# The filler products around the two layer norms and before the cross scores are left out

## The chip, the cores and the metric

One Trainium2 chip, all 8 of its cores. Every core runs the same program on its own share of the data, with no exchange between cores. The metric is device time in microseconds (us) of one execution, which is that of the slowest core.

## The reference, cut to what matters

The reference is one decoder layer in float32, on x of 4 x 512 tokens x 512 and a context of 4 x 64 x 256:

```python
x = layernorm(x + self_attention(x))        # latent attention, 16 heads, RMS norms, rotary keys
x = layernorm(x + cross_attention(x, ctx))  # 16 heads of 32, normalised q and k, 48 + 16 context keys
x = layernorm(x + ffn(x))                   # 6 gated experts (top 6 of 8 gate columns), 2 shared ones
```

`layernorm` takes mean and variance over the 512 columns of a token. The products that the change touches compute nothing of this: their results are never read.

## The kernel before, in words

Each core takes 256 query tokens of one batch element (two tiles of 128, called t = 0 and 1) and all 512 keys. The program has three phases after each other, `attention_phase`, `cross_phase` and `ffn_phase`. Each is a block with one hand-written instruction list per engine, joined by semaphores; at the end of a block all engines meet at a barrier (the rows name it by PEq with line 117 or 1221), and only then does the next block begin. Nearly every float32 product is made of three products of float32r parts (hi by hi, hi by lo, lo by hi), so TensorE (PE) has three products where the mathematics has one.

**End of the self attention.** PE adds the last head's output into the banks Y[0] and Y[1] (line 493). VectorE (DVE) takes the moments of each Y (lines 1084 and 1090), ScalarE (ACT) the square root (871); ACT normalises tile 0 into x1 (874) and DVE tile 1 (1097). PE waits for each tile and turns it, 4 transpositions of 128x128 a tile (line 614). ACT copies the turned tiles into xT_hi (878), DVE computes the rests xT_lo (1110). Before that last step, DVE has four operations on `xbk` in its list (1102). Then comes the barrier. PE's list in this stretch has `fill(LN_FILL)`, 8 products of 128x512, before the transpositions, and `fill(NEXT_FILL)`, 4 such products, after them. Both write the bank QK with a product of weights by themselves (line 602), and nobody waits for them or reads the bank afterwards.

**Beginning of the cross attention.** After the barrier PE projects the queries, `project_q` (lines 1313 and 1319: 4 times one product and 12 more of 128x256), takes the variances (1325), and opens the scores of heads groups d = 0 and 1 (`open_scores`, line 1297). ACT and DVE then make the deviations `xdev` (1483, 1570) on which `end_scores` (1352) waits. PE goes through d = 0 to 3: `open_scores` and `end_scores` for both tiles, after d = 0 also `turn_deviation` (1334). DVE follows with the row maximum and the subtraction (`shift`, lines 1531 and 1535), ACT with the exponential (1460, 1462), DVE with the sums and the scaling (`invert`, 1541, 1543, 1273), POOL (GpSimd) scales the other tile. PE turns the probabilities (`turn_probs`, 1376), ACT and DVE split them (1466, 1548), PE applies them to the values (`attend`) and to the output weights (`output`), both at line 1297. `open_outputs` (1361, 1362) adds x1 and the bias into Y and stands between `turn_probs(0)` and `turn_probs(1)`. Fillers here (line 1367): one product into Y[0] after the two opened scores, one into Y[0] after `turn_deviation`, and `SCORES_FILL`, two, into PT[0] before `turn_probs(0)`. All are 128x512.

**End of the cross attention.** As at the end of the self attention: moments, square root, normalisation (1510 on ACT, 1607 on DVE), transpositions (1304), xT_hi (1514), xT_lo (1612), barrier. PE's list has again 8 fillers before the transpositions and 4 after them (line 1367, into PT[0]).

**Experts.** After the barrier PE makes gate and up products (`gate_up`, 1793, 12 products of 128x256 for each of a and u) and down products (1808). The SyncE queue (SP) loads the raw weights of expert k only after the rests of expert k - 2 have been taken: the load of gate and up of expert 3 stands behind the wait for `dn_lo` of expert 0 (line 1768), and `dn_lo` of expert 0 (DVE, 1692) stands behind ACT's `silu` of both halves of expert 0 (1886) and `split_dn_hi(0)` (1687).

A filler, as written for the self attention:

```python
            def fill(n):
                for _ in range(n):
                    pe.matmul(QK[:, :], wvo_hi[:, 0, 0:P], wvo_hi[:, 0, 0:D], start=True, stop=True)
```

Of the kernel before, what the change touches and what calls it, by code (L numbers as in the profile page):

```python
# [13 lines left out]
P = 128  # L14
B, T, D = 4, 512, 512
# [29 lines left out]
BIASES = 6  # L45


LN_FILL, NEXT_FILL = 8, 4
SCORES_FILL = 2
LOW = 32  # L50
KV_PERIOD = 1
XWQ_PERIOD = 6
# [56 lines left out]
def attention_phase(nc, kept, dram):  # L109
# [7 lines left out]
    with ExitStack() as ctx:  # L117
# [45 lines left out]
        wvo_hi, wvo_lo = m.split("wvo", [P, 2, VO_W])  # L163
# [25 lines left out]
        Y = kept["Y"]  # L189
# [137 lines left out]
        def _(pe):  # L327
# [158 lines left out]
            def output(n):  # L486
                j, o = n // 2, 2 * VD + n % 2 * D
                pe.wait_ge(s["o_lo_kept"], n + 1)
                for t in range(QT):
                    for i, (lhsT, rhs) in enumerate(three(  # L490
                            (o_hi[:, t * P:(t + 1) * P], o_lo[:, t * P:(t + 1) * P]),
                            (wvo_hi[:, j % 2, o:o + D], wvo_lo[:, j % 2, o:o + D]))):
                        mm = pe.matmul(Y[t][:, :], lhsT, rhs, start=False, stop=n == H - 1 and i == 2)
                    mm.then_inc(s["y_done"], 1)
# [27 lines left out]
            def turn_context_keys():  # L522

                pe.wait_ge(s["k_lo_kept"], 2 * PAIRS)
                pe.wait_ge(s["k_scaled"], 3)
                for d in range(DT):
                    mm = pe.transpose(QK[:, d * KEYS:(d + 1) * KEYS], k_sel[0:KEYS, d * P:(d + 1) * P],
                                      ident[0:KEYS, 0:KEYS])
                mm.then_inc(s["turned_k"], 1)
# [16 lines left out]
            def period(n):  # L546
                for t in range(QT):
                    turn(n, t)
                    if n + 1 < H:
                        scores(n + 1, t)  # L550
                    if n == t == 0:
                        k_project(1)
                if n == 0:
                    weigh(0)
                if 0 <= n - 1 - KV_PERIOD < 4:
                    project_ctx(n - 1 - KV_PERIOD)
                if n >= 2:
                    output(n - 2)
                if n:
                    values(n - 1)  # L560
                after_ctx(n)
                if n % 2 == 0 and n // 2 + 2 < PAIRS:
                    q_project(n // 2 + 2)
                if n % 2 == 1 and n // 2 + 2 < PAIRS:
                    k_project(n // 2 + 2)
                if n:
                    weigh(n)
# [28 lines left out]
            early_fill(M, FIRST_FILL)  # L596
            for n in range(H):
                period(n)
            def fill(n):

                for _ in range(n):
                    pe.matmul(QK[:, :], wvo_hi[:, 0, 0:P], wvo_hi[:, 0, 0:D], start=True, stop=True)

            turn_context_keys()
            output(H - 2)
            values(H - 1)
            project_bias()
            output(H - 1)
            fill(LN_FILL)

            for t in range(QT):
                pe.wait_ge(kept[("x1_first", "x1_last")[t]], 1)
                for d in range(DT):
                    mm = pe.transpose(S[t][:, d * P:(d + 1) * P], x1[:, t, d * P:(d + 1) * P], ident[:, :])
                mm.then_inc(s["xT_done"], 1)
            fill(NEXT_FILL)

        @block.scalar
        def _(act):
# [592 lines left out]
def cross_phase(nc, kept, experts, dram):  # L1212
# [8 lines left out]
    with ExitStack() as ctx:  # L1221
        m = Memory(nc, ctx)
        HEADS = P // HD
        wo_hi, wo_lo = m.split("xwo", [P, DT, D])
# [26 lines left out]
        Q, V, SC, Y = m.banks("xQ", 2), m.banks("xV", 2), kept["X"], kept["Y"]  # L1251
        QS, PT, C, X = (Q[0], Q[1], SC[1], Q[0]), Q, V, SC
# [40 lines left out]
        def _(pe):  # L1293
# [7 lines left out]
            def turn_x(t):  # L1301
                pe.wait_ge(kept[("x2_first", "x2_last")[t]], 1)
                for d in range(DT):
                    mm = pe.transpose(X[t][:, d * P:(d + 1) * P], x2[:, t, d * P:(d + 1) * P], ident[:, :])
                mm.then_inc(s["turned_x"], 1)
# [23 lines left out]
            def turn_deviation():  # L1329

                pe.wait_ge(s["set"], 4)
                pe.wait_ge(s["rooted"], 1)
                for t in range(QT):
                    mm = pe.matmul(V[1][:, t * XH:(t + 1) * XH], devT[:, t * P:(t + 1) * P], over_scale[:, :],
                                   start=True, stop=True)
                mm.then_inc(s["turned_dev"], 1)

            def open_scores(d, t):

                if t == 0 and d >= 2:  # L1340

                    pe.wait_ge(s["sub_done"], 2 * (d - 1))

                pe.wait_ge(s["qT_lo"], 3 if d == 1 else d + 1)
                tokens = slice(t * P, (t + 1) * P)
                product(scores_bank(d, t), [((qT_hi[:, d, tokens], qT_lo[:, d, tokens]),
                                             (kb_hi[:, d, :, :].rearrange("p h k -> p (h k)"),
                                              kb_lo[:, d, :, :].rearrange("p h k -> p (h k)")))], open_end=True)

            def end_scores(d, t):  # L1350
                pe.wait_ge(s["rooted"], 3)
                mm = pe.matmul(scores_bank(d, t), dev[:, t * P:(t + 1) * P],
                               bk[:, d, :, :].rearrange("g h k -> g (h k)"), start=False, stop=True)
                if t == QT - 1:
                    mm.then_inc(s["scores_done"], 1)
# [5 lines left out]
                    pe.matmul(Y[t][:, :], ident[:, :], x1[:, t, :], start=True, stop=False)  # L1361
                    pe.matmul(Y[t][:, :], sel[:, QT + BIASES - 2, :], rows[:, :], start=False, stop=False)

            def fill(bank, n):

                for _ in range(n):
                    pe.matmul(bank[:, :], wo_hi[:, 0, 0:P], wo_hi[:, 0, :], start=True, stop=True)

            def turn_probs(d):
                pe.wait_ge(s["first_scaled"], d + 1)  # L1370
                pe.wait_ge(s["last_scaled"], d + 1)
                if d >= 2:
                    pe.wait_ge(s["pT_lo"], d - 1)
                for j in range(2):
                    for t in range(QT):
                        mm = pe.transpose(PT[d % 2][:, j * NQ + t * P:j * NQ + (t + 1) * P],
                                          ex[:, d, t, 2 * j:2 * j + 2, :].rearrange("p h k -> p (h k)"), ident[:, :])
                mm.then_inc(s["turned_p"], 1)
# [12 lines left out]
            def output(d):  # L1391
                if d == 0:
                    pe.wait_ge(s["wo_lo"], 2)
                pe.wait_ge(s["cT_lo"], d + 1)
                for t in range(QT):
                    tokens = slice(t * P, (t + 1) * P)
                    mm = product(Y[t][:, :], [((cT_hi[:, d, tokens], cT_lo[:, d, tokens]),
                                               (wo_hi[:, d, :], wo_lo[:, d, :]))], begun=True, open_end=d < DT - 1)
                    if d == DT - 1:
                        mm.then_inc(s["out_done"], 1)  # L1400
# [13 lines left out]
            pe.wait_ge(kept["xwo_loaded"], 32)  # L1414
            open_scores(0, 0)
            open_scores(1, 0)
            fill(Y[0], 1)
            for d in range(DT):
                for t in range(QT):
                    if d >= 2 or t:  # L1420
                        open_scores(d, t)
                    end_scores(d, t)
                if d == 0:
                    turn_deviation()
                    fill(Y[0], 1)
            fill(PT[0], SCORES_FILL)
            turn_probs(0)
            open_outputs()
            turn_probs(1)
# [7 lines left out]
            attend(3)  # L1437
            output(2)
            output(3)
            fill(PT[0], LN_FILL)  # L1440
            for t in range(QT):
                turn_x(t)
            fill(PT[0], NEXT_FILL)

        @block.scalar
        def _(act):
# [768 lines left out]
```

## Time and profile before

| What | Value |
|---|---|
| Median of 3 runs | 287.12 us (286.62 to 296.75) |
| The profiled execution's own time | 287.24 us |
| Its span on the slowest core (core 7), first to last instruction | 285.4 us |
| Spans of the 8 cores | 278.9 to 285.4 us |
| PE busy on core 7 | 257.3 us, 90% of the span |
| DVE, ACT, POOL busy | 204.3, 166.2, 144.7 us |
| Mean granted TensorE clock per core | 0.965 (core 7) to 0.985 (core 3) of full speed |

The profiled execution is one execution. Its time is 1.8 us more than its longest span (start and end outside the span). Times in rows are us from the first instruction of the core. "PEclk" is the TensorE clock granted by the chip, as a share of 2.4 GHz; its two levels are 1.00 (2.4 GHz) and 0.50 (1.2 GHz), and a value between them is the mean of a stretch that has both. In a timeline row the number in brackets is how long the engine was idle before the row, and behind the arrow stands what released it.

### The profile page before, as it was taken

The page shows a single profiled execution, that of the slowest core. Times are in us where ns is not written, and L with a number is a line of the kernel's source. Part 1 is how long each engine was busy: PE and PEld are TensorE (multiplying, and loading weights), DVE is VectorE, ACT ScalarE, POOL GpSimd, SP SyncE. Part 2 cuts the span into 40 slices and gives each one's busy share as a digit, 9 for nine tenths or more (in the row PEclk, how much of TensorE's full clock was granted, in tenths as well). Part 3 has the DMA queues.
Part 4 walks back from the last instruction along what each step waited for, and adds up shares of the span by engine and source line. Part 5 has one row for each costly group of instructions (what it writes and reads, how often), then busy time and mean ns, then how long its engine had stood idle before and what let it go on. Part 6 is the DMA issues. An engine that isn't in the chain of part 4 may idle for free. (4 is left out here: it accounts for less than half of the span.)

```text
span 285.4 us, 4465 instructions; the slowest of 8 cores (278.9 to 285.4 us)
## 1 busy us (share of the span) xinstructions
PE 257.3 (90%) x1528; PEld 214.7 (75%) x1528; DVE 204.3 (72%) x402; ACT 166.2 (58%) x339; POOL 144.7 (51%) x108
## 2 busy tenths in 40 slices
PE   7999949999799999999996889799889996999992
PEld 7988738677478878788775668586779986999892
DVE  2395696866458798989995484589645989895644
ACT  3388865766357768677869533455637474523342
POOL 3065694382184675957656527443322566653520
PEclk9999997999799999999999999869999997999997
DMA  5991472218017130303000506700024775643001
GB/s 120 310 304 70 100 189 59 98 38 243 26 32 229 55 101 8 106 7 107 0 1 2 147 9 173 272 9 0 2 54 120 199 184 187 227 136 103 0 0 73
DMA packets 15538, 29.27 MB, mean 103 GB/s; under 512 B 2726, under 2 KB 5350, under 8 KB 15516
## 3 DMA queue, kind: packets, MB, share of 16 engines
q1 hardware_dynamic: 15516, 28.99, 34.9%
q8 instruction: 12, 0.20, 0.3%
q14 instruction: 10, 0.08, 0.1%
HBM read 26.95 MB, written 0.52 MB: 96 GB/s over the span
## 5 line engine op out<-in xcount | busy, mean ns | idle before, releaser
L1158 POOL TENSOR_TENSOR wvo_lo<-wvo_raw,wvo_hi 128x1280 fp32r<-128x1280 f32 x8 | 23.5, 2936 | 18.0 <-ACT wvo_hi L714 18.0
L1793 PE MATMUL GU<-xT_hi,gu_hi 128*128 128x256 f32 x112 | 29.3, 292 | 2.7 <-issue 2.2
L725 ACT ACTIVATE X<-X,neg_max 128x512 f32<-128x512 f32 x32 | 21.1, 660 | 15.3 <-DVE neg_max L953 14.8
L1674 POOL TENSOR_TENSOR gu_lo<-gu_raw,gu_hi 128x1536 fp32r<-128x1536 f32 (+1 forms) x8 | 25.4, 3172 | 8.5 <-ACT gu_hi L1664 6.3
L1793 PE MATMUL GU<-xT_hi,gu_lo 128*128 128x256 f32 x112 | 29.0, 289 | 0.0
L970 DVE TENSOR_TENSOR pT_lo<-TR,pT_hi 128x512 fp32r<-128x512 f32 x32 | 21.8, 683 | 9.3 <-ACT pT_hi L732 9.1
L1793 PEld LDWEIGHTS GU<-xT_hi,gu_hi 128*128 128x128 f32 x112 | 22.2, 198 | 3.8 <-issue 2.6
L965 DVE TENSOR_SCALAR probs<-X,inv 128x512 f32<-128x512 f32 x32 | 24.0, 751 | 1.2
L2057 POOL TENSOR_TENSOR fh_lo<-h,fh_hi 128x256 fp32r<-128x256 f32 x12 | 9.3, 772 | 28.7 <-DVE fh_hi L1941 28.7
L953 DVE TENSOR_REDUCE neg_max<-X 128x1 f32<-128x512 f32 x32 | 21.8, 681 | 2.9 <-PE X L441 2.9
L458 PE MATMUL TR<-ident,probs 128*128 128x128 f32 x128 | 20.3, 283 | 2.4 <-DVE probs L965 1.3
L1793 PEld LDWEIGHTS GU<-xT_hi,gu_lo 128*128 128x128 f32 x112 | 22.2, 198 | 0.2
L472 PE MATMUL M<-pT_hi,c_hi 128*128 128x256 f32 x64 | 19.2, 300 | 2.4 <-DVE pT_lo L970 2.4
L242 POOL TENSOR_TENSOR q_lo<-q_rot,q_hi 128x512 fp32r<-128x512 f32 x7 | 9.0, 1280 | 23.2 <-ACT q_hi L691 23.2
L732 ACT ACTIVATE pT_hi<-TR 128x512 fp32r<-128x512 f32 x32 | 18.1, 593 | 4.4 <-PE TR L458 4.3
L458 PEld LDWEIGHTS TR<-ident,probs 128*128 128x128 f32 x128 | 15.6, 145 | 6.4 <-issue 2.5
L1692 DVE TENSOR_TENSOR dn_lo<-dn_raw,dn_hi 128x1024 fp32r<-128x1024 f32 x8 | 17.8, 2225 | 2.8 <-ACT dn_hi L1687 2.6
L1153 POOL TENSOR_TENSOR wqk_lo<-wqk_raw,wqk_hi 128x640 fp32r<-128x640 f32 x8 | 12.5, 1564 | 12.9 <-ACT wqk_hi L721 12.9
L1793 PE MATMUL GU<-xT_lo,gu_hi 128*128 128x256 f32 x112 | 18.4, 287 | 0.0
L472 PE MATMUL M<-pT_lo,c_hi 128*128 128x256 f32 x64 | 18.0, 282 | 0.0
L472 PE MATMUL M<-pT_hi,c_lo 128*128 128x256 f32 x64 | 18.0, 282 | 0.0
L1886 ACT ACTIVATE silu<-GU,bias 128x256 f32<-128x256 f32 x16 | 7.4, 473 | 17.1 <-PE GU L1793 17.1
(408 smaller groups left out, 819.2 us busy)
## 6 DMA issues: line engine op xcount, KB each, us to landing
gu_raw<-in_wgu_dram SPq DMA_DIRECT2D x6, 1024.0 KB, 7.9
wvo_raw<-in_wvo_dram SPq DMA_DIRECT2D x8, 640.0 KB, 5.1
dn_raw<-in_wdn_dram SPq DMA_DIRECT2D x6, 512.0 KB, 5.3
wqk_raw<-in_wqk_dram SPq DMA_DIRECT2D x8, 320.0 KB, 6.8
stage<-in_xwkv_dram SPq DMA_DIRECT2D x2, 1024.0 KB, 7.9
stage<-in_xwq_dram SPq DMA_DIRECT2D x1, 1024.0 KB, 6.9
stage<-in_xwo_dram SPq DMA_DIRECT2D x1, 1024.0 KB, 6.9
gu_raw<-in_wsu_dram SPq DMA_DIRECT2D x2, 512.0 KB, 5.5
```

The source lines that it names most:

```text
L458: mm = pe.transpose(TR[t][:, k * P:(k + 1) * P], probs[:, t, k * P:(k + 1) * P], ident[:, :])
L472: mm = pe.matmul(latent, lhsT, rhs, start=k == 0 and i == 0, stop=k == TT - 1 and i == 2)
L725: act.activation(S[t][:, :], S[t][:, :], ACT.Exp, bias=neg_max[:, n % 2, t:t + 1], scale=1.0, accum_out=total[:, n % 2, t:t + 1]).then_inc ...
L732: act.activation(pT_hi[:, :, t * P:(t + 1) * P], TR[t][:, :].rearrange("p (k q) -> p k q", k=TT), ACT.Copy).then_inc(s["pT_hi_kept"], 1)
L953: dve.tensor_reduce(neg_max[:, n % 2, t:t + 1], S[t][:, :], AX.X, ALU.max, negate=True)\
L965: dve.tensor_scalar(probs[:, t, :], S[t][:, :], inv[:, n % 2, t:t + 1], None, ALU.mult)\
L970: dve.tensor_tensor(pT_lo[:, :, t * P:(t + 1) * P], TR[t][:, :].rearrange("p (k q) -> p k q", k=TT), f32(pT_hi[:, :, t * P:(t + 1) * P]), ...
L1153: pool.tensor_tensor(wqk_lo[:, j % 2, :], wqk_raw[:, j % 2, :], f32(wqk_hi[:, j % 2, :]), ALU.subtract)\
L1158: pool.tensor_tensor(wvo_lo[:, j % 2, :], wvo_raw[:, j % 2, :], f32(wvo_hi[:, j % 2, :]), ALU.subtract)\
L1674: pool.tensor_tensor(gu_lo[:, k % 2, 0:POOL_D, 0:width(k)], gu_raw[:, k % 2, 0:POOL_D, 0:width(k)], f32(gu_hi[:, k % 2, 0:POOL_D, 0:width( ...
L1692: dve.tensor_tensor(dn_lo[:, k % 2, :, :], dn_raw[:, k % 2, :, :], f32(dn_hi[:, k % 2, :, :]), ALU.subtract).then_inc(s["dn_lo"], 1)
L1793: mm = pe.matmul(GU[k % 2 * HT + a][:, u * NQ:(u + 1) * NQ], lhsT, rhs, start=i == 0, stop=i == len(steps) - 1)
```

## The change

All calls of both `fill` functions, the functions themselves and their three constants are taken out. That is 12 products at the end of the self attention, 4 in the scores of the cross attention, and 12 at its end. The fillers of the first stage (`early_fill`) and the warm-up products stay. No wait, no other instruction and no order changes.

```diff
-LN_FILL, NEXT_FILL = 8, 4
-SCORES_FILL = 2
...
-            def fill(n):
-
-                for _ in range(n):
-                    pe.matmul(QK[:, :], wvo_hi[:, 0, 0:P], wvo_hi[:, 0, 0:D], start=True, stop=True)
-
             turn_context_keys()
             output(H - 2)
             values(H - 1)
             project_bias()
             output(H - 1)
-            fill(LN_FILL)
 
             for t in range(QT):
                 pe.wait_ge(kept[("x1_first", "x1_last")[t]], 1)
                 for d in range(DT):
                     mm = pe.transpose(S[t][:, d * P:(d + 1) * P], x1[:, t, d * P:(d + 1) * P], ident[:, :])
                 mm.then_inc(s["xT_done"], 1)
-            fill(NEXT_FILL)
...
-            def fill(bank, n):
-
-                for _ in range(n):
-                    pe.matmul(bank[:, :], wo_hi[:, 0, 0:P], wo_hi[:, 0, :], start=True, stop=True)
-
...
             open_scores(0, 0)
             open_scores(1, 0)
-            fill(Y[0], 1)
             for d in range(DT):
                 for t in range(QT):
                     if d >= 2 or t:
...
                 if d == 0:
                     turn_deviation()
-                    fill(Y[0], 1)
-            fill(PT[0], SCORES_FILL)
             turn_probs(0)
             open_outputs()
             turn_probs(1)
...
             output(2)
             output(3)
-            fill(PT[0], LN_FILL)
             for t in range(QT):
                 turn_x(t)
-            fill(PT[0], NEXT_FILL)
```

## Rows read from the trace of the kernel before

**Rows 1.** The head of the page.

```profile
span 285.4 us, 4465 instructions; the slowest of 8 cores (278.9 to 285.4 us)
```

**Rows 2.** Spans and mean granted clock of the cores, two of eight.

```profile
core 3: 278.9 us, clock 0.985
...
core 7: 285.4 us, clock 0.965
```

**Rows 3.** Timeline of core 7 around the first layer norm.

```profile
164.76 2.00 PE L602 MATMUL QK<-wvo_hi 128*128 128x512 f32 x8
...
167.03 1.09 PE L614 MATMUL X<-ident,x 128*128 128x128 f32 x8 [0.27 <-ACT x L874]
...
167.87 1.17 PE L602 MATMUL QK<-wvo_hi 128*128 128x512 f32 x4
169.06 0.69 DVE L1110 TENSOR_TENSOR xT_lo<-X,xT_hi 128x512 fp32r<-128x512 f32 x1
...
170.08 0.35 PE L1313 MATMUL xQ<-sel,rows 64*128 64x256 f32 x1 [1.04 <-PEq L117]
```

**Rows 4.** Timeline of core 7 around the second layer norm.

```profile
205.97 1.98 PE L1367 MATMUL xQ<-xwo_hi 128*128 128x512 f32 x8
...
208.25 1.09 PE L1304 MATMUL X<-ident,x 128*128 128x128 f32 x8 [0.30 <-ACT x L1510]
...
209.57 0.69 DVE L1612 TENSOR_TENSOR xT_lo<-X,xT_hi 128x512 fp32r<-128x512 f32 x1 [1.00 <-ACT xT_hi L1514]
...
210.73 0.36 PE L1793 MATMUL GU<-xT_hi,gu_hi 128*128 128x256 f32 x1 [0.46 <-PEq L1221]
```

**Rows 5.** Chain of core 7 that ended last: start, length, what (two pieces).

```profile
215.20 2.89 PE GU L1793 x24
...
221.83 8.65 DMA gu_raw<-in_wgu_dram
```

**Rows 6.** Timeline of PE on core 7 in the experts, at both clocks.

```profile
237.78 0.41 PE L1793 MATMUL GU<-xT_hi,gu_hi 128*128 128x256 f32 x1 [2.22 <-issue]
237.99 0.41 PE L1793 MATMUL GU<-xT_hi,gu_lo 128*128 128x256 f32 x1
...
241.51 0.28 PE L1793 MATMUL GU<-xT_hi,gu_hi 128*128 128x256 f32 x1
241.62 0.28 PE L1793 MATMUL GU<-xT_hi,gu_lo 128*128 128x256 f32 x1
```

**Rows 7.** Busy time by stretch, PEclk third from last: core 3, then core 7 twice.

```profile
180.00:193.00 13.00, 12.29 (x62) 9.36 (x62) 11.85 (x34) 7.22 (x24) 4.49 (x9) 0.87 0.01 5
...
180.00:193.00 13.00, 11.15 (x49) 8.87 (x48) 9.48 (x25) 7.21 (x21) 6.06 (x8) 0.74 0.34 115
...
230.00:250.00 20.00, 17.78 (x114) 16.38 (x113) 18.02 (x22) 10.78 (x11) 13.55 (x9) 0.91 0.68 207
```

**Rows 8.** First and last start of two lines on PE: core 3, then core 7.

```profile
L1313 PE MATMUL xQ<-sel,rows x3: 350/381/381, 167.1 to 173.4; 64*128 64x256 f32 x3
...
L1793 PE MATMUL GU<-xT_hi,gu_hi x112: 278/283/384, 206.3 to 266.5; 128*128 128x256 f32 x112
...
L1313 PE MATMUL xQ<-sel,rows x3: 353/381/381, 170.1 to 176.4; 64*128 64x256 f32 x3
...
L1793 PE MATMUL GU<-xT_hi,gu_hi x112: 278/283/420, 210.7 to 273.0; 128*128 128x256 f32 x112
```

**Rows 9.** Timeline of core 7 in the cross scores.

```profile
182.80 0.39 PE L1352 MATMUL X<-xbk,xdev 96*128 96x256 f32 x1 [1.85 <-DVE xdev L1570]
...
184.73 0.80 PE L1367 MATMUL Y<-xwo_hi 128*128 128x512 f32 x1
...
186.63 0.76 DVE L1531 TENSOR_REDUCE mx<-X 128x8 f32<-128x384 f32 x2 [1.07 <-PE X L1352]
...
189.98 0.71 PE L1367 MATMUL xQ<-xwo_hi 128*128 128x512 f32 x2
...
195.15 0.69 DVE L1548 TENSOR_TENSOR xpT_lo<-xQ,xpT_hi 128x512 fp32r<-128x512 f32 x1 [0.29 <-ACT xpT_hi L1466]
```

## The prediction, made before the changed kernel ran

> **What bounds the kernel now.** I read the head of the page first, then the cores, then the chain that ended last, and then the timeline at the three places of the change. The span is 285.4 us [rows 1], and its execution took 287.24 us, so 1.8 us lie outside the span; the median of the runs is 287.12 us, 0.1 us below. The cores do the same work, yet they range from 278.9 to 285.4 us, and the longest span goes with the lowest mean clock, the shortest with the highest [rows 2]. So the first thing to see is that TensorE's clock takes part in who is slowest. The second is the chain: from 210.7 us on it runs through PE's gate and up products of expert 0, by way of ACT and DVE to the weight load of expert 3 that starts at 221.83 us, and after it through PE again [rows 5]. What PE loses just behind the second norm, the load of expert 3 loses too. The third is the two norms. There PE is idle apart from fillers and transpositions: from the fillers' start at 164.76 to 170.08 us, and from 205.97 to 210.73 us [rows 3, 4]. What ends these stretches is the barrier, and before it DVE's last step (169.06 + 0.69 = 169.75, 209.57 + 0.69 = 210.26 us), not the fillers.
>
> **The fillers' own time.** At the norms it costs nothing. The first eight run from 164.76 to 166.76 us, and the transpositions start at 167.03, released by ACT's normalised tile; the last four end at 169.04, before DVE's 169.75 [rows 3]. At the second norm it is 205.97 to 207.95 before 208.25 [rows 4]. Taking them out gains 0 here, between 0 and at most the 0.1 us by which four products might hold up a transposition.
>
> In the scores they do stand in the way. The first (into Y[0], while PE waits 1.85 us for `xdev` until 182.80) is covered. The second starts at 184.73 [rows 9], and behind it are the score products for which DVE's row maximum sits idle 1.07 us, until 186.63. One filler of 128x512 takes as long as two of 128x256, that is 2 x 0.21 = 0.42 us at the low clock, 0.24 at the full one [rows 6]. The two before `turn_probs(0)`, from 189.98 on, hold PE for 0.5 to 0.8 us and with it the later `turn_probs(1)`; DVE waits only 0.29 us for what follows from that, at 195.15 [rows 9]. From there to the end of the phase each engine hands on what it gets. Gain: 0.24 at least, 0.42 + 0.29 = 0.7 us at most. I take 0.6, near the upper end, since core 7, whose rows these are, sets the time.
>
> **The clock.** This is the term that decides. Nothing in the program asks for it, so I bound it by rows. At the low clock the products of 128x256 start every 0.21 us, at the full clock every 0.11 to 0.12 [rows 6]. A low stretch of T us filled with products so loses (1 - 0.12/0.21) T = 0.43 T. What one lasts: in 180 to 193 us core 3 shows PEclk 0.87, core 7 0.74 [rows 7]; (1 - 0.87) x 2 x 13 = 3.4 us, and 6.8 us. Of the eight cores four show 0.87 and four 0.74 there, and none is free. The price agrees with the length of the stage: from the first product behind one barrier to the first behind the next, core 3 takes 206.3 - 167.1 = 39.2 us, core 7 210.7 - 170.1 = 40.6 us [rows 8]. 3.4 us more of low clock cost 1.4 us, and 0.43 x 3.4 = 1.5.
>
> The Trainium skill has another price (TensorE: Matmul & The Clock Gate, "HAM oscillation — how this bites in real kernels"): half of the throttled time. By it 3.4 us would cost 1.7 instead of 1.5 us, and the sum below would be some 0.5 us higher; I stay with the measured 0.43.
>
> Will the clock fall at the norms? With the fillers it does not: no core shows less than 1.00 there. Without them PE is idle for about 2.1 us (to 167.03), has eight transpositions of 0.1 us each, and is idle again for 2.0 us until 170.08 [rows 3]; at the second norm about 2.1 us and 1.4 us [rows 4]. Two places of this trace are like that. Before the scores PE is idle 1.85 us and has sparse work on both sides [rows 9], and there all eight cores fell. In the experts PE is idle for 2.22 us between dense work [rows 6], and two of eight cores fell (2 and 7; core 7's 0.91 in 230 to 250 us is 3.6 us of low clock [rows 7]). The first norm will be as empty as the first of these places, or emptier: I take a fall for 9 cores in 10. The second has a shorter rest after its transpositions: 7 in 10.
>
> Where does such a low stretch lie? It begins around the end of the empty time and goes on into the projections (PE has 8 us of products behind 170.08) or the gate and up products. If it is a short one (3.4 us) with up to 1 us over the empty time, 2.4 us of products are hit; if a long one (6.8 us) with about 1 us, up to 6. So a fall costs between 0.43 x 2.4 = 1.0 and 0.43 x 6 = 2.6 us; middle 1.8. Both places pass their loss on: behind the first norm PE's projections feed the variances and all of the scores; behind the second they are on the chain [rows 5]. No slack hides it: DVE waits for PE in both.
>
> **Sum.** First norm 0.9 x 1.8 = 1.6; second 0.7 x 1.8 = 1.3, to which I add 0.3 because the time is that of the slowest of eight cores, which is more likely one that pays at both; scores -0.6. Together +2.6 us. Against the execution's own 287.24 us that is 289.8 us, and as the median lies 0.1 us lower, 289.7 us.
>
> **The rivals.**
>
> *The clock stays up, and only the fillers' own time goes.* This is the case on the other side. The idle pieces at the norms are 2.1, 2.0 and 1.4 us, each no longer than the 2.22 us in the experts over which six cores kept the full clock [rows 6], and the transpositions lie between them. Then only the scores change: -0.24 to -0.7 us, with the cores' waits shorter, 287.1 - 0.6 = 286.5 us. It decides if no core that matters falls at either norm. Against it speaks that 1.85 us with sparse neighbours lowered all eight. Chance 0.12.
>
> The Trainium skill speaks for this rival (same page, "Why this matters for your kernels"): it warns of idle gaps between bursts only above a length that is greater than any of the three here. By that rule alone the result would be 286.5 us; the fall after 1.85 us of idle time [rows 9] does not agree with it.
>
> *Only one norm loses the clock.* The second is the emptier case for doubt, since dense work is nearer on both sides. Then 1.8 - 0.6 = +1.2, 288.3 us. Chance 0.15.
>
> *Long stretches at both.* The slowest core has the 6.8 us kind twice, as core 7 has it in the scores now, or one more fall appears in the scores or the experts because everything is shifted. 2.6 + 2.6 - 0.3 = +4.9, 292.0 us, and with another fall of 1.5 us in the experts 293.5 us. For it: the metric picks the worst of eight cores. Chance 0.18.
>
> **How the numbers follow.** Forecast 0.55, no fall 0.12, one norm 0.15, long stretches 0.18. The range from 286.9 to 292.8 us takes in all of the one-norm case and most of the long stretches, and leaves out about half of the no-fall case and the worst of the long one, together some 0.18. About 2% (5.7 us) is what a measurement of this kernel can tell from no change, so faster means under 281.4 and slower over 292.9 us. No case is under 281.4: 0.02 for the unknown. Over 292.9: the upper half of the long case and a bit of the unknown, 0.12. Within: 0.86.
>
> **What the profile of the changed kernel would show.** PEclk of 0.5 for 3.4 or 6.8 us behind one or both norms on most cores, and products of 128x256 there with 0.21 us from start to start. From the barrier at line 117 to the one at line 1221, at least 1 us more than now on most cores, although DVE's row maximum waits less than 1.07 us. Transpositions that start as long after the last output product as now. The load of expert 3 later by as much as PE lost in all. The forecast is wrong if the clock stays at 1.00 from the first norm to the scores (then the no-fall case holds), if the low stretches come but the stage is no longer (a wait I have not seen hid them), or if the transpositions come earlier without the fillers (then these were in the way).

## The result, and the profile after

| | Before | After |
|---|---|---|
| Median of 20 runs each | 286.91 us | 290.22 us |
| Ratio, with its 95% interval | | 1.0116 [1.009, 1.0143] |
| The profiled execution's own time | 287.24 us | 290.91 us |
| Spans of the 8 cores in it | 278.9 to 285.4 us | 284.4 to 289.1 us |
| Mean of the 8 spans | 282.4 us | 286.7 us |

The kernel without the fillers is 1.2% slower, 3.3 us: inside 2%, but the interval does not reach down to 1. The medians are over all 20 executions, while every ratio here leaves out those in which the chip slowed some cores whatever the kernel; four of the kernels run below have no ratio, and of them mainly the profile is read.

The head of the page and its row of granted clock in 40 slices, of the kernel after (each slice is 7.2 us, so the 6 and 8 of slices 24 and 25, counted from 1, are 166 to 181 us, behind the first norm, and the 7 and 8 of slices 30 and 31 are 210 to 224 us, behind the second):

```profile
span 289.1 us, 4409 instructions; the slowest of 8 cores (284.4 to 289.1 us)
...
PEclk9999999999599999999999968979978999999999
```

The cores, span and mean granted clock, of the kernel after:

```profile
core 0: 284.4 us, clock 0.953
...
core 2: 289.1 us, clock 0.956
...
core 7: 288.7 us, clock 0.948
```

Before, the cores had 0.965 to 0.985 [rows 2]; now all have 0.948 to 0.956. The kernel does less on PE and takes longer. Where the clock is low can be read stage by stage. Busy time by stretch on core 2, the slowest (columns as in rows 7, PEclk third from last):

```profile
160.00:180.00 20.00, 16.12 (x89) 12.79 (x89) 10.75 (x28) 8.11 (x20) 9.08 (x4) 0.83 0.36 108
180.00:193.00 13.00, 9.31 (x59) 7.32 (x58) 9.73 (x23) 6.44 (x19) 5.59 (x5) 0.97 0.45 153
193.00:205.00 12.00, 10.92 (x48) 6.45 (x46) 9.31 (x25) 6.76 (x18) 4.01 (x8) 0.89 0.00 1
205.00:225.00 20.00, 16.08 (x98) 14.37 (x99) 8.48 (x23) 8.71 (x15) 4.77 (x2) 0.83 0.18 63
```

As in the prediction, the share missing from 1.00, times two, times the length of the stretch, is the time at the low clock: (1 - 0.83) x 2 x 20 = 6.8 us behind the first norm, and as much behind the second. Before, both stretches stood at 1.00, as on core 7:

```profile
160.00:180.00 20.00, 18.31 (x109) 13.84 (x110) 11.72 (x28) 8.77 (x23) 10.07 (x5) 1.00 0.42 121
...
205.00:225.00 20.00, 19.24 (x139) 17.24 (x139) 12.02 (x22) 10.18 (x14) 8.95 (x4) 1.00 0.34 93
```

The same arithmetic on the other cores: behind the first norm all eight fell, seven of them for 6.8 us and one for 3.4; behind the second all eight, four for 6.8 and four for 3.4.

The timeline of core 2 at the first norm, in the scores, and at the second norm (lines 606, 1304, 1310, 1362, 1352, 1295, 1593, 1774 are 614, 1313, 1319, 1376, 1361, 1304, 1612, 1793 of before):

```profile
165.90 0.39 PE L491 MATMUL Y<-wvo_hi,o_lo 128*128 128x512 f32 x1
168.40 1.97 PE L606 MATMUL X<-ident,x 128*128 128x128 f32 x8 [2.11 <-ACT x L865]
171.46 0.55 PE L1304 MATMUL xQ<-sel,rows 64*128 64x256 f32 x1 [1.09 <-PEq L115]
...
172.31 0.41 PE L1310 MATMUL xQ<-xT_hi,xwq_lo 128*128 128x256 f32 x1
172.53 0.41 PE L1310 MATMUL xQ<-xT_hi,xwq_hi 128*128 128x256 f32 x1
...
175.58 0.29 PE L1310 MATMUL xQ<-xT_hi,xwq_hi 128*128 128x256 f32 x1
175.70 0.28 PE L1310 MATMUL xQ<-xT_hi,xwq_lo 128*128 128x256 f32 x1
...
191.96 0.91 PE L1362 MATMUL xQ<-ident,ex 128*128 128x128 f32 x4 [1.15 <-POOL ex L1264]
192.66 1.91 PE L1352 MATMUL Y<-x,ident 128*128 128x512 f32 x2
...
211.28 1.09 PE L1295 MATMUL X<-ident,x 128*128 128x128 f32 x8 [2.12 <-ACT x L1491]
...
212.60 0.69 DVE L1593 TENSOR_TENSOR xT_lo<-X,xT_hi 128x512 fp32r<-128x512 f32 x1 [1.00 <-ACT xT_hi L1495]
213.76 0.55 PE L1774 MATMUL GU<-xT_hi,gu_hi 128*128 128x256 f32 x1 [1.39 <-PEq L1212]
```

Three things are to be seen. The norms are no shorter: from the last output product to the first product behind the barrier it is 5.16 us at the first norm and 4.6 at the second on every core, with and without fillers; on this core the eight transpositions took 1.97 us instead of 1.09 because the low clock began at them (at 168.3 us), and still the barrier came no later. The products behind the first norm start 0.22 us apart until 175.5 us, and 0.12 after it. And between the two, before `turn_probs(0)`, PE is idle 1.15 us where two fillers stood, and on this core the clock fell there a second time, at 192.16 us.

The chain that ended last, of the kernel after (start, length, what):

```profile
213.76 5.46 PE GU L1774 x24
219.22 1.56 PE X L1820 x12
...
241.15 1.60 issue
242.75 5.99 PE GU L1774 x48
```

The first 24 gate and up products had 3.10 us before, on core 7:

```profile
210.73 3.10 PE GU L1793 x24
```

The weight load of expert 3 is no longer on the chain. PE is idle 1.60 us before expert 3, where it was idle 2.22 on core 7 [rows 6]. What ends the 1.60 us is not the load but DVE's list: the last rests of the gate weights (`gu_lo`) stand behind `dn_lo`, and PE starts 0.1 us after them, at 242.75. DVE on core 2:

```profile
238.00 4.05 DVE L1673 TENSOR_TENSOR dn_lo<-dn_raw,dn_hi 128x1024 fp32r<-128x1024 f32 x1
241.97 0.68 DVE L1660 TENSOR_TENSOR gu_lo<-gu_raw,gu_hi 128x512 fp32r<-128x512 f32 x1
```

In the kernel before five of the eight cores had 1.60 to 1.62 us here as well; only cores 2, 4 and 7 were idle longer, 2.08 to 2.22 us.

First and last start of the two lines that bound the cross stage, core 2 (rows 8 are the same of before):

```profile
L1304 PE MATMUL xQ<-sel,rows x3: 381/515/548, 171.5 to 179.3; 64*128 64x256 f32 x3
...
L1774 PE MATMUL GU<-xT_hi,gu_hi x112: 278/283/552, 213.8 to 276.5; 128*128 128x256 f32 x112
```

Put together, as means over the eight cores: the end of the self attention 164.1 to 164.9 us, which is ahead of the change; the cross stage, first product behind the first norm to first behind the second, 39.9 to 42.0 (213.8 - 171.5 = 42.3 on core 2); from there to the end 73.2 to 74.6. The sum of the changes, 0.8 + 2.1 + 1.4, is the 4.3 us of the mean spans; 3.5 of it lie behind a norm.

### The profile page after: what moved, and what is told of

Same layout as the page of the kernel before. It is cut to its first block and busy times, and to the rows that moved or that the text cites. A ratio compares the mean times of both kernels' runs of the same rounds, so it can differ in the third digit from the quotient of the medians.

```text
span 289.1 us, 4409 instructions; the slowest of 8 cores (284.4 to 289.1 us)
## 1 busy us (share of the span) xinstructions
PE 254.5 (88%) x1500; PEld 211.2 (73%) x1500; DVE 205.9 (71%) x402; ACT 166.3 (58%) x339; POOL 144.7 (50%) x108
## 5 line engine op out<-in xcount | busy, mean ns | idle before, releaser
L456 PE MATMUL TR<-ident,probs 128*128 128x128 f32 x128 | 19.5, 275 | 2.4 <-DVE probs L956 1.3
L1673 DVE TENSOR_TENSOR dn_lo<-dn_raw,dn_hi 128x1024 fp32r<-128x1024 f32 x8 | 20.2, 2526 | 1.0 <-ACT dn_hi L1668 0.8
L456 PEld LDWEIGHTS TR<-ident,probs 128*128 128x128 f32 x128 | 15.0, 140 | 6.2 <-issue 2.1
```

The source lines that it names most:

```text
L456: mm = pe.transpose(TR[t][:, k * P:(k + 1) * P], probs[:, t, k * P:(k + 1) * P], ident[:, :])
L1673: dve.tensor_tensor(dn_lo[:, k % 2, :, :], dn_raw[:, k % 2, :, :], f32(dn_hi[:, k % 2, :, :]), ALU.subtract).then_inc(s["dn_lo"], 1)
```

## The experiments

My theory: the fillers cost no time at the norms, and what they gave was the clock; each norm without them costs about 2 us on the core that falls. The main rival was that the time came from the scores' side (a fall of its own at `turn_probs(0)`, where core 2 lost 1.6 us), the other that the norms' fillers at the two places do not act alone. A "fall" is a stretch at the low clock, short (3.4 us) or long (6.8 us). "Stage" below is the cross stage as just defined; "expert part" runs from its end to the end of the kernel. All edits are made to the kernel before, and every ratio is to it.

| Kernel | Fillers left | Ratio | Cores that fell behind norm 1 / norm 2 |
|---|---|---|---|
| first norm's out | 16 | 1.0074 [1.0022, 1.0126] | 8 / 0 |
| second norm's out | 16 | 1.0056 [1.001, 1.0102] | 0 / 8 |
| both norms' out | 4 | 1.0108 [1.0057, 1.0159] | 8 / 7 |
| scores' out | 24 | 0.9998 [0.9967, 1.0029] | 0 / 0 |
| after (all out) | 0 | 1.0116 [1.009, 1.0143] | 8 / 8 |
| half at each norm (4 and 2) | 16 | 1.0011 [0.9975, 1.0047] | 0 / 0 |
| none behind the transpositions | 20 | none | 8 / 3 |
| none ahead of them | 12 | none | 4 / 1 |

### Only the first norm's fillers out

```diff
-            fill(LN_FILL)
...
-            fill(NEXT_FILL)
```

> Only the 12 fillers of the first norm are left out; those in the scores and at the second norm stay. Theory (the clock is what costs): on all 8 cores the granted clock falls to 0.5 behind the first norm and stays at 1.00 behind the second. From the first query projection to the first product that ends a score, 12.7 us before, it takes 14.1 to 15.4 us, as in the changed kernel (mean +2.0 us); from the second norm's barrier to the end nothing changes. Time about +2.0 us against before, ratio 1.007. Rival (the loss sits at one norm only, the second, because the first is made good by waits further on): the stretch to the scores is longer, but from the projection to the first gate product the mean over the cores stays within 0.5 us of before's 39.9 us, ratio 1.000.

Busy time by stretch on core 0:

```profile
163.00:178.00 15.00, 11.10 (x55) 9.28 (x56) 7.55 (x22) 4.58 (x11) 5.73 (x3) 0.77 0.47 138
...
205.00:225.00 20.00, 19.22 (x140) 17.26 (x139) 12.13 (x21) 9.92 (x14) 8.94 (x4) 1.00 0.35 96
```

0.77 behind the first norm, (1 - 0.77) x 2 x 15 = 6.9 us, and 1.00 behind the second. All eight cores fell at the first and none at the second; the ratio is +2.1 us. From the first projection to the first product of `end_scores` it takes 14.1 to 15.4 us instead of 12.7.

### Only the second norm's fillers out

```diff
-            fill(PT[0], LN_FILL)
...
-            fill(PT[0], NEXT_FILL)
```

> Only the 12 fillers of the second norm are left out. Theory: clock 0.5 for 3.4 or 6.8 us behind the second norm on all 8 cores, none behind the first; from the first gate product to the end 74.1 us (3.4 us) or 75.0 us (6.8 us) instead of 72.6, mean +1.5 to +2 us; the stage before it as in before (39.2 or 40.6 us). Ratio 1.006. Rival (the experts wait for the weight load of expert 3 in any case, so the loss is hidden on most cores): the clock falls, but the end stays 72.6 us behind the first gate product on cores that have no fall later, ratio 1.000.

```profile
163.00:178.00 15.00, 13.66 (x82) 10.18 (x81) 9.66 (x24) 5.46 (x14) 6.34 (x4) 1.00 0.42 114
...
205.00:225.00 20.00, 18.61 (x133) 17.40 (x132) 11.23 (x22) 8.58 (x11) 5.88 (x3) 0.91 0.43 126
```

The same view of the same core: now 1.00 at the first norm and 0.91 behind the second (3.6 us). All eight cores fell there, four for 3.4 us and four for 6.8. The expert part takes 73.9 to 74.5 us with a short fall and 75.2 or 75.3 with a long one, against 72.6 without any; two cores fell once more at the wait for expert 3 and took 77.5 and 77.7. The ratio is +1.6 us. Each norm has its own price, and the two come near the whole: 0.7% and 0.6% against 1.2%, each known to about 0.5%.

### Both norms' fillers out, the scores' kept

```diff
-LN_FILL, NEXT_FILL = 8, 4
+LN_FILL, NEXT_FILL = 0, 0
```

> All 24 fillers of the two norms are left out, the 4 in the scores stay: the changed kernel with the scores' fillers back. Theory (additive): +2.1 us for the first norm and +1.6 us for the second, all 8 cores fall at both, ratio 1.012 to 1.014, a little above the changed kernel's 1.0116 since the scores' fillers still take their 0.1 to 0.6 us; falls as late as 189 to 192 us can appear here too, as they come from when the low stretch behind the first norm ended. Rival (the scores' fillers are what kept the clock up late in the scores): no core falls behind the first turn_probs, and the ratio is below the changed kernel's, 1.009 or less.

1.0108 beside 1.0116 for the whole change: the norms' fillers are nearly all of it, as far as intervals of 0.5% to either side can tell. All eight cores fell behind the first norm and seven behind the second. Core 3 did not, with no filler there:

```profile
205.00:225.00 20.00, 16.73 (x128) 15.65 (x129) 12.35 (x25) 9.01 (x13) 8.01 (x4) 1.00 0.39 133
```

None of its eight cores fell late, behind `turn_probs(0)`. That could be by the scores' fillers or by chance. In these kernels a late fall came only on cores that had not fallen in the scores' wait: with the scores' fillers in place four such cores (1 and 3 here, 1 and 3 of the first experiment) did not; without them two of two in the kernel after did (+1.6 us each), but none of eight in the next experiment but one, and one of eight in a later kernel.

### Only the scores' fillers out

```diff
-            fill(Y[0], 1)
...
-                    fill(Y[0], 1)
-            fill(PT[0], SCORES_FILL)
```

> Only the 4 fillers in the cross scores are left out. Theory: they stand in the way; the row maximum of d = 1 starts 0.24 us (full clock) to 0.42 us (low clock) earlier, the stage from projection to first gate product takes 39.0 or 39.9 us instead of 39.2 or 40.6. Time -0.3 to -0.7 us, ratio 0.998. Rival (they also keep the clock up later in the stage: in the changed kernel cores 2 and 5 fell at 192.2 and 189.1 us, later than any core of before, and lost 1.6 us behind turn_probs(0)): at least one core falls after 188 us, its stage from turn_probs(0) on takes 17.2 us instead of 15.6, and the ratio is 1.000 or above.

The ratio, 0.9998, shows no gain, but its interval (0.9 us to either side) would also hold the one expected. The stage tells more. It comes out at 39.1 us instead of 39.2 on four of the five cores with a short fall in the scores (39.4 on the fifth), and at 40.0 instead of 40.6 on the three with a long one. The timeline of DVE in this kernel, core 3 (short) and core 5 (long):

```profile
182.38 0.68 DVE L1528 TENSOR_REDUCE mx<-X 128x8 f32<-128x384 f32 x2
...
183.96 0.75 DVE L1538 TENSOR_REDUCE sm<-ex 128x8 f32<-128x384 f32 x2 [0.23 <-ACT ex L1459]
...
184.62 0.76 DVE L1528 TENSOR_REDUCE mx<-X 128x8 f32<-128x384 f32 x2 [0.58 <-PE X L1352]
```

On core 3 the row maximum does not wait for PE at all, so PE's fillers stood in nobody's way; on core 5 it waits 0.58 us, less than the 1.07 of before [rows 9], and there their 0.6 us came back. The slowest core of an execution can be slow for what it lost elsewhere; whether that is why the median shows nothing is not settled.

### The scores' wait filled

```diff
-            fill(Y[0], 1)
+            fill(Y[0], 8)
...
-                    fill(Y[0], 1)
-            fill(PT[0], SCORES_FILL)
```

> All norm fillers stay. In the scores the one filler in front of the wait for the deviations becomes eight (1.9 us, as long as PE is idle there), the three later ones are left out. Theory (the clock falls there because PE is idle for 1.85 us with sparse work around it): with the wait filled no core, or few, falls to 0.5 between the projection and the end of the cross stage, and the stage takes 38.3 to 38.7 us on all cores instead of 39.2 or 40.6: ratio 0.995. Rival (the sparse work behind the wait, the small products of turn_deviation, lowers the clock by itself): the cores still fall, stage 39 to 40.5 us, ratio 0.998 to 1.000; if the eight fillers run past the wait, the scores come later by what they exceed it, at most 0.2 us.

PE on core 0, the fillers and the product that had waited 1.85 us [rows 9]; and busy time by stretch:

```profile
180.24 2.00 PE L1367 MATMUL Y<-xwo_hi 128*128 128x512 f32 x8
...
182.50 0.39 PE L1352 MATMUL X<-xbk,xdev 96*128 96x256 f32 x1 [0.27 <-DVE xdev L1568]
```

```profile
180.00:193.00 13.00, 11.10 (x60) 7.67 (x59) 10.81 (x28) 7.01 (x21) 5.86 (x8) 1.00 0.26 86
```

No core falls in the stage any more (all eight did before), yet it takes 39.2 us on all of them, not the 38.3 to 38.7 expected, and as much as before with a fall of 3.4 us. So that fall was free: DVE sets the pace of the scores, and PE has room for it. Only the next 3.4 us cost 1.4. The ratio is 0.9981 [0.9947, 1.0014], not told from no change.

### Fillers at one side of the transpositions only

```diff
-LN_FILL, NEXT_FILL = 8, 4
+LN_FILL, NEXT_FILL = 8, 0
```

> NEXT_FILL = 0: the four fillers behind the transpositions are left out at both norms, the eight ahead of them and those in the scores stay. Theory (what counts is how empty the whole stretch around the transpositions is, not one gap): now only 2.0 us at the first norm and 1.4 us at the second are empty, half of what the changed kernel has; so some cores fall and not all, 2 to 5 of 8 at the first norm and 0 to 2 at the second. Rival (one idle gap of about 2 us is enough by itself, as with the 1.85 us in the scores): all 8 fall at the first norm, since its gap of 2.0 us is still there.

```diff
-LN_FILL, NEXT_FILL = 8, 4
+LN_FILL, NEXT_FILL = 0, 4
```

> LN_FILL = 0: the eight fillers ahead of the transpositions are left out at both norms, the four behind them stay. Theory: 2.1 us of idle time at each norm, with transpositions and 0.9 us of fillers behind; 0 to 4 of 8 cores fall at each norm. Rival (one gap of about 2 us is enough): all 8 fall at both norms and the proj-to-scores stretch and the experts take as long as in the changed kernel.

PE at the first norm, without the four behind (core 0), and then without the eight ahead (core 7):

```profile
165.29 1.98 PE L602 MATMUL QK<-wvo_hi 128*128 128x512 f32 x8
167.57 1.10 PE L614 MATMUL X<-ident,x 128*128 128x128 f32 x8 [0.31 <-ACT x L874]
170.63 0.35 PE L1313 MATMUL xQ<-sel,rows 64*128 64x256 f32 x1 [1.96 <-PEq L117]
...
171.51 0.42 PE L1319 MATMUL xQ<-xT_hi,xwq_hi 128*128 128x256 f32 x1
```

```profile
164.34 1.51 PE L614 MATMUL X<-ident,x 128*128 128x128 f32 x8 [2.10 <-ACT x L874]
165.50 2.05 PE L602 MATMUL QK<-wvo_hi 128*128 128x512 f32 x4
167.86 0.54 PE L1313 MATMUL xQ<-sel,rows 64*128 64x256 f32 x1 [0.30 <-PEq L117]
```

With eight ahead alone, all eight cores fell at the first norm (I had expected two to five) and three at the second. From 165.29 to 170.63 us PE had its fillers for 2 us, then transpositions, then nothing; the clock fell 0.8 us into the projections. With four behind alone, four fell at the first norm and one at the second. The dear part is not in the number of fillers, but in leaving one side empty. Nor does the longest idle piece decide: at the second norm three cores fell with 1.39 us behind the transpositions, and one with 2.12 us ahead of them. Without those ahead, a fall begins at the transpositions, and then the fillers behind run slowly too (2.05 us for four, before 1.17) and end late: the first norm took 5.4 to 5.9 us on three cores, the second 5.8 instead of 4.6 on core 7. Here a filler did stand in the way.

### Half at each side

```diff
-LN_FILL, NEXT_FILL = 8, 4
+LN_FILL, NEXT_FILL = 4, 2
```

> LN_FILL = 4, NEXT_FILL = 2: half of the fillers at both norms, the idle time is cut into four pieces of at most 1.5 us. Theory (the total of empty time decides): it is about 2.5 us out of 5.2 now, few cores fall, 0 to 2 of 8 at each norm, ratio 1.000 to 1.002. Rival (PE has to be busy without a break, half a fill is as good as none): most cores fall at both norms, ratio 1.008 to 1.012.

It has no ratio, and only four of its cores can be read at the norms; none of these fell. The same kernel once more, with all eight:

> Again LN_FILL = 4, NEXT_FILL = 2, since the execution profiled before was disturbed on four cores; of its four undisturbed cores none fell at either norm. Theory (half the fillers, spread, hold the clock): 0 to 1 of 8 cores fall at each norm, ratio 0.999 to 1.002. Rival (only luck on four cores): 3 or more of 8 fall at the first norm, ratio 1.004 or above.

```profile
163.00:178.00 15.00, 11.91 (x75) 9.18 (x73) 8.68 (x23) 5.76 (x14) 8.08 (x4) 1.00 0.27 73
205.00:225.00 20.00, 17.86 (x133) 16.12 (x133) 12.01 (x22) 10.42 (x14) 8.89 (x4) 1.00 0.25 69
```

These are the rows of core 0. The clock is 1.00 at both norms on all eight cores, and the ratio is 1.0011. Six products at both sides hold what eight at one side do not.

### More gaps filled

In the kernel before, PE is idle at other places too (core 7): 1.79 us at 36 us (before `weigh(0)`), 2.21 at 40 (behind it), 1.72 at 156 (before the last but one `values`), 2.22 at 236 (before expert 3) [rows 6], and falls lie next to each on some cores. If a theory says that a gap costs clock, filling them must pay. First the last two, with the scores' wait. The waits of the gate products for `silu_done` and `h_done` also move ahead of those for the weights, so that the fillers may write into GU:

```diff
+                if n == H - 1:
+                    early_fill(S[0], 7)
                 if n:
                     values(n - 1)
...
+                if k == 3 and a == 0:
+                    for _ in range(7):
+                        pe.matmul(GU[k % 2 * HT][:, :], xT_hi[:, 0, 0:P], xT_hi[:, 0:2, :].rearrange("p d q -> p (d q)"), start=True, stop=True)
                 if a == 0:
                     pe.wait_ge(s["gu_lo"], k + 1)
```

> From the kernel with the filled wait (norm fillers kept, eight fillers in the scores' wait, none later there) two more idle gaps are filled with seven products of 128x512 each: the 1.7 us before the values of head 14 (PE idle 155.70 to 157.43 us in before), and the 1.6 to 2.2 us before the gate products of expert 3. Theory: no core falls after 150 us; the experts take 72.6 us on all cores instead of up to 75.9, the last output of the self attention comes 0.5 to 1.4 us earlier on the cores that fell at 155 to 160 us. Ratio 0.990 to 0.994. Rival (the cost of these falls is given back at the next wait, as that of one fall in the scores was: 39.2 us with it and without): the falls are gone, the ratio stays at 0.998.

This kernel has no ratio. Three of its executions can be compared, 284.09 to 285.14 us, with two of the kernel before on the same chip, 286.73 and 287.23: some 2 us less, from few executions. The profile has no fall at 150 to 165 us and none in the experts on any core (before: four and two), the expert part takes 72.6 to 73.2 us, and one core fell late in the scores, at 188.6 us. Then the early ones too, with the two fillers before `turn_probs(0)` back:

```diff
                 if n == 0:
+                    early_fill(M, 7)
                     weigh(0)
+                    early_fill(TR[1], 8)
```

> The kernel with filled gaps (seven fillers before the values of head 14, seven before the gate products of expert 3, eight in the scores' wait), with three places more: seven fillers before the first weighing of the values, where PE is idle 1.8 us at 36 us, eight before the query projection of pair 2, idle 2.2 us at 40 us, and the two before turn_probs(0) back. Theory: no fall at 40 to 50 us, where 5 of 8 cores of the kernel before fell for 3.4 or 10.2 us; the last output of the self attention comes at 161 to 163 us on the cores without a fall at 72 us (161.9 to 165.9 before), experts 72.6 to 73.2 us; longest span 281 to 283 us, ratio 0.983 to 0.990. Rival (falls that early are given back before the end of the self attention, because there DVE and ACT are as late as PE): the falls are gone but the last output comes at 163.5 us and later, ratio 0.993 to 0.998.

PE on core 0 at the new fillers, and three of its cores:

```profile
36.06 1.79 PE L364 MATMUL M<-cT_hi,ident_r 128*128 128x512 f32 x7
38.00 0.38 PE L472 MATMUL M<-pT_hi,c_hi 128*128 128x256 f32 x1 [0.15 <-DVE pT_lo L974]
...
39.54 2.00 PE L364 MATMUL TR<-cT_hi,ident_r 128*128 128x512 f32 x8
41.90 0.36 PE L409 MATMUL QK<-qaT_hi,wqk_hi 128*128 128x256 f32 x1 [0.36 <-DVE k_lo L952]
```

```profile
core 0: 278.4 us, clock 0.989
...
core 3: 282.6 us, clock 0.983
...
core 5: 284.7 us, clock 0.974
```

0.993 [0.9896, 0.9963], 2.0 us faster than the kernel before and the only version whose ratio is clearly below 1. Before the last products two falls to 0.50 are left in the eight cores (core 3 at 73.9 us, core 5 at 13.0), the stage is 39.2 us everywhere, and the self attention ends at 162.3 us in the mean (164.1 in the kernel before; on the same chip 164.7 with half the fillers and 163.8 with both norms' out).

The gain is smaller than the 0.983 to 0.990 expected. In the profiled execution core 5 was slowest, with its fall at 13 us, a place that this kernel does not fill. And the expert part took 74.0 to 75.1 us, with the clock low there in another way. Core 5:

```profile
226.00:241.00 15.00, 15.00 (x96) 14.17 (x96) 14.56 (x22) 9.86 (x12) 8.95 (x6) 0.81 0.64 210
```

This 0.81 is no mean of 1.00 and 0.50, but a third level that the trace records for the whole stretch. All eight cores had it in the experts: the four that took 74.0 us for 15 us, the other four (74.8 to 75.1) for 23 to 25 us. The version before, with the same fillers before expert 3 and no such stretch, took 72.6 to 73.2. The two other kernels profiled on this chip (both norms' out, and half at each norm) had it on all eight cores too, for 15 to 30 us. There the expert part took 73.4 to 76.5 us, so its length on this chip says nothing about fillers; the ratios are to the kernel before on the same chip.

## Why the prediction came out as it did

**The fillers' own time at the norms is nothing: right.** 5.16 and 4.6 us with and without them, so transpositions start as long after the last output product as before.

**The scores: mis-sized.** The step took -0.6 us; the fillers out alone gave a ratio of 0.9998. That ratio alone could not tell 0.6 us from nothing (its interval is 0.9 us to either side); the stages can. The term was reckoned from core 7, on which DVE waited for PE after a long fall, and there the 0.6 is right; on a core with a short fall it is 0.1. The bound "0.24 at least" was wrong: it took for granted that DVE waits on every core.

**The clock falls at both norms: right, and surer than I said.** I gave 9 and 7 cores in 10. Over three kernels it was 24 of 24 at the first norm and 23 of 24 at the second. The fall after 1.85 us of idle time with sparse work around [rows 9] was the place to reason from. The 2.22 us before expert 3 [rows 6] was misread: I took it for a gap over which six cores kept the clock, but five of these six were idle only 1.60 us there. Of the three cores idle 2.08 us and more, two fell.

**The price: right in kind, a little low.** 1.8 us a fall was taken, from 1.0 to 2.6. At the first norm it was 2.0 us in the mean (1.4 to 2.8), at the second 1.3 to 2.7 against an expert part with no fall (72.6 us). The stretch begins partly in the empty time, as assumed: where it began at the transpositions, 6.8 us cost 1.5 to 2.0 us, and where it began near the first projection, 2.8. The Trainium skill reckons half of the throttled time (TensorE: Matmul & The Clock Gate, "HAM oscillation — how this bites in real kernels"); the estimate by it is 3.4 us for a whole 6.8 us stretch. The rows gave 0.43 of it, 2.9, which the 2.8 of the cores hit in full agrees with better.

**What was not foreseen: one more fall before `turn_probs(1)`.** Cores 2 and 5 take 17.2 us instead of 15.6 from `turn_probs(0)` to the last output product of the stage, and core 2 is the slowest. I had named such a fall only as part of the rival with long stretches. Whether the scores' fillers had prevented it is not settled.

**The sum.** +2.6 us was forecast for the median, +3.3 us came: scores -0.1 on most cores instead of -0.6, and the norms' own two terms, 1.6 + 1.6, against ratios of 1.0074 and 1.0056, 2.1 + 1.6 us, each with an interval of more than 1 us to either side. So the term for the scores is the one clearly mis-sized, and its 0.5 us are most of the 0.7 us that were missing. In the kernel after no core falls at the wait for expert 3 (two did), and this is why the expert part grew by 1.4 us in the mean, not by 2.0. The idle time there is 1.60 to 1.63 us on all its cores. In the eight kernels in which that place was neither filled nor at the 0.81 clock, none of the 45 cores idle for 1.59 to 1.68 us fell there, and 11 of the 19 idle for 1.90 to 3.47 us did. The load of expert 3 starts 13.7 us after the first gate product on core 2, instead of 11.1, as late as the prediction said; it no longer sets the end, since DVE's list ends the wait.

**The rivals.** "The clock stays up" fell with the windows of after. The rule that speaks for it (the Trainium skill, TensorE: Matmul & The Clock Gate, "Why this matters for your kernels") warns of idle gaps only above a length that none of these reaches: 2.11 and 1.09 to 1.96 us at the first norm, 2.12 and 1.39 us at the second. All eight cores fell at both places, so this case does not agree with the rule read as one about each gap by itself: between the two gaps stood eight transpositions, and the clock fell all the same. "One norm only" fell too. "Long stretches at both" describes three of the eight cores in the kernel after (1, 2 and 6), the slowest among them.

## What to carry to other kernels

Products that compute nothing can be worth their place, and what shows it is not their own time but the granted clock by stage, core by core, with and without them. Six were enough here on both sides of a thin piece of work; eight on one side were not. And a fall costs only where PE sets the pace: look first whether the engine behind it waits for it. Filling the gap before the scores gave nothing that can be told (0.9981); with the gaps ahead of dense PE work filled too it was 0.993.

## What the runs showed that I had not expected

- A fall of 3.4 us in the scores costs nothing (stage 39.2 us with it and without it), while the next 3.4 us cost 1.4.
- Where the fillers stand counts for more than how many they are: 8 fillers, then 8 transpositions, then 1.96 us idle let all eight cores fall; 4 fillers, transpositions, 2 fillers none of eight. Whether the transpositions count as work for the clock is not shown, since no kernel changes them alone.
- Ahead of the last products a low stretch is 3.4 or 6.8 us long (10.2 on some cores near 40 us), so one place costs two different sums on two cores of one execution.
- With the experts' start slower, every core is idle 1.60 us before expert 3, as five of eight were before, and nobody fell there; two of the three with 2.08 to 2.22 us did. So a fall at one place may go with one fewer elsewhere.
- On one chip all eight cores ran 15 to 30 us of the experts at a clock of 0.81, in three different kernels.
